# Unit matrix products without a reader in TensorE's waits behind the attentions, around the rotation and ahead of the third projections

## The chip, the cores and the metric

One Trainium2 chip, all 8 of its cores; each runs the same program on its own half of a batch element. The metric is the device time in microseconds (us) of the slowest core. A profiled execution gives the span of each core, and of every instruction the start and the duration; it also gives the granted clock of TensorE, which in this kernel is at one of two levels, 1.2 GHz (0.50) or 2.4 GHz (1.00).

## What is computed

Four blocks in a row on x (4 x 512 x 288, float32), each driven by a condition vector: L0, attention with 16 heads and a mixture of four experts; L1, a rotation of a 64-dimensional subspace; L2, attention with normalised queries and keys, and an MLP; L3, attention and an MLP. Cut to what matters:

```python
# L0, L2 and L3 (heads, biases and gates left out)
h = _modulate(_ln(x), sh_msa, sc_msa)
q, k, v = split(h @ w_qkv + b_qkv)
o = softmax(q @ k.T * hd ** -0.5) @ v
x = x + g_msa * (o @ w_proj + b_proj)
h = _modulate(_ln(x), sh_mlp, sc_mlp)
x = x + g_mlp * (gelu(h @ w1 + b1) @ w2 + b2)    # L0: four experts, two of them weighted per row
# L1
U, _ = jnp.linalg.qr(P); R = expm(A)              # A: skew, from the condition
z = x @ U
x = x + (z @ R - z) @ U.T
```

## The kernel before

A core holds 512 rows of x in SBUF as four tiles of 128 rows. In the program the attention and MLP blocks are layers 0, 1 and 2; the rotation stands between layers 0 and 1. In the last layer only the core's own 256 rows (two tiles) have queries and an MLP. Each engine has its own instruction list, written by hand in program order, and waits on semaphores; no scheduler changes the order. Matrix products run with weights and activations split into a high and a low part (`three`: seven products of 512, 288 or 256 columns for one 128-row result), a few in plain float32; the trace records a plain float32 product as two instructions, each with a weight load of its own. PSUM has 8 banks of 512 columns. `open_bank` waits until the last reader of the bank's earlier contents has signalled, `filled` is the reader's wait, `read` its signal.

What TensorE does around the places of the change, in its own order:

- Behind each attention the output projection ends (`project`, L589). `after_attention` (L776) then turns the normalised rows, tile by tile, with `rows_transposed` (L421): for each tile it waits for `row_normalised`, which is ready after VectorE has gated the projection, added it to x, taken the row statistics, and GpSimd has computed the root. A tile takes two whole transposes (L431) and three products with the identity 32 columns wide (L434). ScalarE then writes `h_full` and `h_high` for three chunks in turn (`modulated`, L1203 and L1204), VectorE the low part `h_low` (L1393), and the first products of `hidden` (L782, `three`, L442 to L446) wait for the chunks one by one.
- The rotation's last two tiles (loop at L886) run after the last expert: `rot_turned` (L851, three transposes) waits for x after the experts, ScalarE copies the result, `rot_into` (L858) multiplies by U, ScalarE copies again, `rot_back` (L866) multiplies by the rotation, and VectorE adds it to x and normalises the row (`rotated`). Then come four tiles of `rows_transposed(1, "T1", t)` and the row-wise projections of layer 1 (`project_rows`), which wait for the three chunks as `hidden` does.
- Ahead of layer 2 the last two tiles of `rows_transposed(2, "T1", t)` (loop at L902) stand behind the last MLP product of layer 1, and the projections `project_qk` of layer 2 behind them. These are the third projections of the title.

Bank 7 (`HH_BANK`) serves the small eigenvalue and rotation products and, in layers 1 and 2, a third of the score maxima; banks 4 and 5 serve the maxima, the projections and the MLP's output. The identity `eye` is the first 128 columns of the constant tile `first`. In the second half of layer 0's attention the kernel already issues products that nobody reads (`product_for_nobody`, L510).

Of the kernel before, what the change touches and what calls it, by code (L numbers as in the profile page):

```python
# [26 lines left out]
P = 128  # L27
B, N, C = 4, 512, 288
TB = N // P
# [179 lines left out]
def build(nc, dram, known=None):  # L209
    ctx = ExitStack()  # L210
    with ctx:
# [16 lines left out]
        eye, pick, before = first[:, 0:P], first[:, P:P + G], first[:, P + G:P + G + E * E]  # L228
# [74 lines left out]
        with ExitStack() as scope:  # L303
# [5 lines left out]
            turned = sb("turned", [D, D], F32, scope)  # L309
# [30 lines left out]
        def open_bank(pe, key, b):  # L340
            i = opened[b]
            opened[b] += 1
            book.banks[key] = (b, i)
            if i:
                pe.wait_ge(book.sem(f"bank_read_{b}"), i)
            return ps[:, b, :]

        def bank_filled(key):
            return book.sem(f"bank_filled_{book.banks[key][0]}"), 1
# [6 lines left out]
        def read(*key):  # L356
            return book.sem(f"bank_read_{book.bank_of(key)[0]}"), 1
# [47 lines left out]
        def _(pe):  # L405
# [16 lines left out]
            def rows_transposed(l, kind, t, last_t=TB - 1):  # L422

                if t == 0:
                    for c in range(NC3):
                        t_banks[c] = open_bank(pe, (l, kind, c), c)
                pe.wait_ge(*on("row_normalised", (l, kind, t)))
                for c in range(NC3):
                    o = t_banks[c][:, t * P:(t + 1) * P]
                    if c < 2:  # L430
                        done = nc.tensor.transpose(o, xhat[:, t, c * P:(c + 1) * P], eye)  # L431
                    else:
                        for r in range(0, R3, RS):
                            done = mmul(o[r:r + RS, :], xhat[:, t, 2 * P:C], eye, start=True, stop=True)  # L434
                    if t == last_t:
                        done.then_inc(*bank_filled((l, kind, c)))

            def three(out, w, h, stop=True, ready=lambda c: None):

                for c in range(2):  # L440
                    ready(c)
                    mmul(out, w[0][c], h[0][c], start=(c == 0), stop=False)  # L442
                    mmul(out, w[0][c], h[1][c], start=False, stop=False)  # L443
                    mmul(out, w[1][c], h[0][c], start=False, stop=False)  # L444
                ready(2)
                return mmul(out, w[0][2], h[0][2], start=False, stop=stop)  # L446
# [159 lines left out]
            def side(*slot):  # L606
                for item in SIDE.get(slot, ()):
                    {"gram": gram_product, "step": schur_row, "fix": fixing_product, "pivot": pivot_row, "turn": rotation_turned, "skew": skew_product,
                     "fold": fold_product, "norm": norm_moved, "series": series_product, "square": square_product,
                     "mods": lambda pair: mods(*pair)}[item[0]](item[1])  # L610
# [165 lines left out]

            def after_attention(l):
                side("after", l)
                for t in range(NQ[l] // P):
                    rows_transposed(l, "T2", t, NQ[l] // P - 1)  # L780

            def hidden(l, e):  # L782

# [63 lines left out]
            def rot_turned(t):  # L847
                bank = open_bank(pe, ("rT", t), SUMS)
                pe.wait_ge(*on("x_after_mlp", (0, E - 1, t)))
                for c in range(NC3):  # L850
                    done = nc.tensor.transpose(bank[0:CH, c * P:(c + 1) * P], x[:, t, c * CH:(c + 1) * CH], eye)  # L851
                done.then_inc(*bank_filled(("rT", t)))

            def rot_into(t):
                bank = open_bank(pe, ("rZ", t), HH_BANK)
                wait_read(pe, "rT", t)
                for c in range(NC3):
                    done = mmul(bank[0:D, 0:P], u_c[:, c, :], xT[:, t % 2, c, :], start=(c == 0), stop=(c == NC3 - 1))  # L858
                done.then_inc(*bank_filled(("rZ", t)))

            def rot_back(t):
                bank = open_bank(pe, ("rX", t), SIDE_BANK)
                wait_read(pe, "rZ", t)
                if t == 0:
                    wait_read(pe, "ROT")
                mmul(bank[:, 0:C], zT[:, t % 2, :], w_rot[:, :], start=True, stop=True).then_inc(*bank_filled(("rX", t)))  # L866
# [18 lines left out]
                    hidden_out(0, e, t, beside)  # L885
            for t in range(TB - 2, TB):  # L886
                rot_turned(t)
                rot_into(t)
                rot_back(t)
            for t in range(TB):  # L890
                rows_transposed(1, "T1", t)
            for t in range(TB):
                project_rows(1, "q", t)
                project_rows(1, "k", t)
# [5 lines left out]
            for t in range(TB):  # L900
                hidden_out(1, 0, t, () if t < 2 else (lambda: None, lambda t=t: rows_transposed(2, "T1", t - 2)))
            for t in range(TB - 2, TB):  # L902
                rows_transposed(2, "T1", t)
            attention(2)
            after_attention(2)
            hidden(2, 0)
# [1150 lines left out]
```

## Time and profile before

| | |
|---|---|
| time, median of 3 runs | 736.64 us (733.27, 736.97, 736.64) |
| time of the profiled execution | 731.36 us |
| its span on the slowest core (core 4) | 729.5 us, 1.9 us less than its time |
| spans of the other cores | 716.1 to 726.4 us |
| mean granted clock of TensorE, by core | 0.855 (core 4) to 0.867 |
| busy on core 4: TensorE, VectorE, ScalarE, GpSimd | 577.7, 399.5, 263.6, 180.5 us |

Times inside an execution are counted from the start of the span of the core in question. "Idle before" in a row of the timeline is the idle time of the engine just before the instruction, with the instruction that ended it. A granted clock between 0.50 and 1.00 is the mean over a stretch in which it changed. The end of a matrix product is modelled and includes the time in which its last results leave the array, so that neighbouring products overlap in the records.

### The profile page before, as it was taken

The numbers are of one execution on the slowest core, as the hardware profiler recorded it, in microseconds if no ns is written. First come the engines' busy times: TensorE is split into PE (matmuls) and PEld (weight loads), VectorE is DVE, ScalarE is ACT, GpSimd is POOL, SyncE is SP. The second block draws the span as 40 slices with busy tenths as digits, with TensorE's granted clock in tenths as the row PEclk, the third lists the DMA queues.
The fourth block names the chain that finished last, engine by engine and source line by source line (L and its number), as shares of the span: only waits on it lengthen the run. The fifth ranks groups of instructions, "written<-read, shape, count | busy, mean of one in ns | idle before, by whom it ended". The sixth has DMA issues, their size and how long they took to land.

```text
span 729.5 us, 8873 instructions; the slowest of 8 cores (716.1 to 729.5 us)
## 1 busy us (share of the span) xinstructions
PE 577.7 (79%) x2972; PEld 383.0 (53%) x2972; DVE 399.5 (55%) x1097; ACT 263.6 (36%) x429; POOL 180.5 (25%) x175
## 2 busy tenths in 40 slices
PE   3745888887988979899997986447999798648877
PEld 2423523333655757687775855233454487444447
DVE  5656867753344552766668445636762425437531
ACT  1400125432315501624517214202686370404743
POOL 5000013200013510453716213000241161201613
PEclk9975779987798955999999877568999999767989
DMA  8765311202211010150611300464111330541100
GB/s 205 207 214 138 83 33 42 66 1 66 91 53 31 12 62 1 40 165 1 201 38 49 108 7 12 166 179 121 40 61 43 108 98 7 170 134 34 43 1 16
DMA packets 30902, 57.38 MB, mean 79 GB/s; under 512 B 3238, under 2 KB 16554, under 8 KB 30858
## 3 DMA queue, kind: packets, MB, share of 16 engines
q1 hardware_dynamic: 26988, 50.17, 23.9%
q10 hardware_dynamic: 3870, 6.65, 2.7%
q8 instruction: 24, 0.39, 0.2%
q14 instruction: 20, 0.16, 0.1%
HBM read 45.63 MB, written 10.03 MB: 76 GB/s over the span
## 4 chain that ended last, share of the span: by engine, by line
PE 50%; DVE 25%; DMA 10%; issue 5%; ACT 5%; SPq 3%; POOL 1%; DVEq 1%; ACTq 0%
PE ps L558 6%; DVE mx L1433 5%; PE ps L538 5%; DMA qT<-q_parts 4%; PE ps L442 4%; PE ps L813 4%; PE ps L507 4%; PE ps L443 3%; PE ps L444 3%; PE ps L815 3%; PE ps L814 3%; PE ps L589 3%; DMA qT<-xhat 2%; DMA q_parts<-pT 2%; DVE w_l L1403 2%
## 5 line engine op out<-in xcount | busy, mean ns | idle before, releaser
L1433 DVE TENSOR_REDUCE mx<-ps 128x1 f32<-128x512 f32 x160 | 103.3, 685 | 58.8 <-PE ps L507 49.3
L1270 ACT ACTIVATE pT<-ps 128x512 f32<-128x512 f32 x160 | 89.9, 597 | 106.3 <-PE ps L538 100.7
L1093 POOL TENSOR_TENSOR w_l<-stage,w_h 128x1152 fp32r<-128x1152 f32 (+1 forms) x21 | 49.9, 2380 | 233.4 <-ACT w_h L1212 233.4
L507 PE MATMUL ps<-kT,qT 128*128 128x512 f32 x160 | 72.7, 489 | 36.6 <-DMA qT<-q_parts 32.1
L1099 POOL TENSOR_TENSOR hid_l<-hid,hid_h 128x512 fp32r<-128x512 f32 (+1 forms) x54 | 65.6, 1217 | 130.7 <-ACT hid_h L1309 130.1
L538 PE MATMUL ps<-qT,kT 128*128 128x512 f32 (+1 forms) x192 | 75.6, 436 | 9.4 <-DMA qT<-xhat 8.4
L813 PE MATMUL ps<-w_h,hid_h 128*128 128x288 f32 x198 | 67.8, 343 | 5.5 <-DVE w_l L1403 5.5
L1307 ACT ACTIVATE hid<-ps,b 128x512 f32<-128x512 f32 (+1 forms) x54 | 35.1, 650 | 79.0 <-PE ps L446 77.4
L814 PE MATMUL ps<-w_l,hid_h 128*128 128x288 f32 x198 | 62.8, 317 | 0.0
L815 PE MATMUL ps<-w_h,hid_l 128*128 128x288 f32 x198 | 62.8, 317 | 0.0
L558 PE MATMUL ps<-pT,vals 128*32 128x512 f32 (+1 forms) x384 | 60.8, 603 | 1.9 <-ACT pT L1270 1.5
L507 PEld LDWEIGHTS ps<-kT,qT 128*128 128x128 f32 x160 | 34.4, 221 | 52.5 <-issue 33.5
L538 PEld LDWEIGHTS ps<-qT,kT 128*128 128x128 f32 x192 | 36.7, 205 | 36.3 <-issue 26.8
L442 PE MATMUL ps<-h_high,w_h 128*128 128x512 f32 (+1 forms) x108 | 48.2, 446 | 5.4 <-ACT h_high L1204 4.7
L627 PE MATMUL ps<-schur,first 64*64 64x65 f32 x126 | 23.8, 277 | 32.6 <-DVEq L1625 28.4
L813 PEld LDWEIGHTS ps<-w_h,hid_h 128*128 128x128 f32 x198 | 41.1, 208 | 11.9 <-issue 10.1
L443 PE MATMUL ps<-h_low,w_h 128*128 128x512 f32 (+1 forms) x108 | 43.6, 403 | 0.0
L444 PE MATMUL ps<-h_high,w_l 128*128 128x512 f32 (+1 forms) x108 | 43.5, 403 | 0.0
L627 PEld LDWEIGHTS ps<-schur,first 64*64 64x64 f32 x126 | 13.9, 155 | 53.6 <-DVEq L1625 43.7
L814 PEld LDWEIGHTS ps<-w_l,hid_h 128*128 128x128 f32 x198 | 41.5, 210 | 0.1
L815 PEld LDWEIGHTS ps<-w_h,hid_l 128*128 128x128 f32 x198 | 41.4, 209 | 0.0
L1242 ACT ACTIVATE xhat<-ps 8x512 f32<-8x512 f32 (+3 forms) x15 | 7.7, 512 | 89.9 <-PE ps L523 89.9
(252 smaller groups left out, 1026.2 us busy)
## 6 DMA issues: line engine op xcount, KB each, us to landing
stage<-in_L_w SPq DMA_DIRECT2D x24, 576.0 KB, 4.1
mod_columns<-in_mod_columns SPq DMA_DIRECT2D x6, 864.0 KB, 7.2
kT<-k_parts SPq DMA_DIRECT2D x12, 432.0 KB
qT<-q_parts SPq DMA_DIRECT2D x8, 432.0 KB
k_parts<-pT ACTq DMA_DIRECT2D x6, 512.0 KB, 4.0
stage<-in_L_w_qkv SPq DMA_DIRECT2D x6, 432.0 KB, 3.3
stage<-in_L_w SPq DMA_DIRECT2D x6, 432.0 KB, 4.1
stage<-in_w_skew SPq DMA_DIRECT2D x6, 384.0 KB, 4.1
```

The source lines that it names most:

```text
L442: mmul(out, w[0][c], h[0][c], start=(c == 0), stop=False)
L443: mmul(out, w[0][c], h[1][c], start=False, stop=False)
L444: mmul(out, w[1][c], h[0][c], start=False, stop=False)
L507: mmul(bank, qT[:, g, j, t * P:(t + 1) * P], kT[:, g // 2, j, :], start=True, stop=True).then_inc(*bank_filled((l, "M", k)))
L538: done = mmul(bank[:, i * n:(i + 1) * n], kT[:, g // 2, h, kb * P:(kb + 1) * P], qT[:, g, h, 0:n], start=True, stop=True)
L558: done = mmul(av_bank[0][HP * j:HP * (j + 1), 0:n], vals[:, kb, HP * h:HP * (h + 1)], pT[:, step % 2, u * n:(u + 1) * n], start=(kb == 0), ...
L813: mmul(bank[:, 0:C], hi, w2_h[:, m, :], start=(m == 0), stop=False)
L814: mmul(bank[:, 0:C], hi, w2_l[:, m, :], start=False, stop=False)
L815: done = mmul(bank[:, 0:C], lo, w2_h[:, m, :], start=False, stop=(m == MH - 1))
L1099: gp.tensor_tensor(hid_l[:, m, 0:n], hid[m % 3][:, 0:n], hid_h[:, m, 0:n].bitcast(F32), ALU.subtract).then_inc(*sig("hidden_low", (l, e, m)))
L1270: run(pT[:, step % 2, j * N:(j + 1) * N], bank, ACT.Exp, scale=SCALE).then_inc(*read(l, "S", beat))
L1433: v.tensor_reduce(mx[g % 2][:, t * G + j:t * G + j + 1], bank, AX_X, ALU.max).then_inc(*read(l, "M", k))
```

## The change

A new function issues `n` products of the identity with itself, 128 x 128 in plain float32, into the first 128 columns of one PSUM bank. It waits for nothing but the bank. The last product but one signals the bank as filled, and the last one signals it as read, so that the next user of the bank goes on without another engine. Nothing reads the result. There are 88 such products, in 14 batches:

- behind each of the three attentions: 8 ahead of the transposes and 8 behind them;
- in the rotation of each of the last two tiles: 4 between `rot_turned` and `rot_into`, 4 between `rot_into` and `rot_back`, in bank 4;
- behind the last transposes of layer 1: 8;
- ahead of each of the last two tiles of the transposes of layer 2: 4, and 8 behind the last of them.

All but the rotation's go into bank 7. No instruction of another engine changes.

```diff
+            def products_for_nobody(key, n, b=HH_BANK):
+
+                bank = open_bank(pe, ("nobody",) + key, b)
+                for i in range(n):
+                    done = mmul(bank[:, 0:P], eye, eye, start=True, stop=True)
+                    if i == n - 2:
+                        done.then_inc(*bank_filled(("nobody",) + key))
+                done.then_inc(*read("nobody", *key))
+
...
             def after_attention(l):
                 side("after", l)
+                products_for_nobody(("before", l, "T2"), 8)
                 for t in range(NQ[l] // P):
                     rows_transposed(l, "T2", t, NQ[l] // P - 1)
+                products_for_nobody(("behind", l, "T2"), 8)
...
             for t in range(TB - 2, TB):
                 rot_turned(t)
+                products_for_nobody(("turned", t), 4, 4)
                 rot_into(t)
+                products_for_nobody(("into", t), 4, 4)
                 rot_back(t)
             for t in range(TB):
                 rows_transposed(1, "T1", t)
+                if t == TB - 1:
+                    products_for_nobody(("behind", 1, "T1"), 8)
...
             for t in range(TB - 2, TB):
+                products_for_nobody(("before", t), 4)
                 rows_transposed(2, "T1", t)
+            products_for_nobody(("behind", 2, "T1"), 8)
             attention(2)
```

TensorE's instructions behind the attention of layer 0, before and now (`first` holds the identity, `xhat` the normalised rows, `h_high` and `w_h` are operands of the first expert):

```order
L589 MATMUL ps<-w_proj,oT 128x288 x12
L431 MATMUL ps<-first,xhat 128x128 x2
L434 MATMUL ps<-first,xhat 32x128 x3
L431 MATMUL ps<-first,xhat 128x128 x2
L434 MATMUL ps<-first,xhat 32x128 x3
L431 MATMUL ps<-first,xhat 128x128 x2
L434 MATMUL ps<-first,xhat 32x128 x3
L431 MATMUL ps<-first,xhat 128x128 x2
L434 MATMUL ps<-first,xhat 32x128 x3
L442 MATMUL ps<-h_high,w_h 128x512
```

```order
L598 MATMUL ps<-w_proj,oT 128x288 x12
L442 MATMUL ps<-first 128x128 x8
L431 MATMUL ps<-first,xhat 128x128 x2
L434 MATMUL ps<-first,xhat 32x128 x3
L431 MATMUL ps<-first,xhat 128x128 x2
L434 MATMUL ps<-first,xhat 32x128 x3
L431 MATMUL ps<-first,xhat 128x128 x2
L434 MATMUL ps<-first,xhat 32x128 x3
L431 MATMUL ps<-first,xhat 128x128 x2
L434 MATMUL ps<-first,xhat 32x128 x3
L442 MATMUL ps<-first 128x128 x8
L451 MATMUL ps<-h_high,w_h 128x512
```

The rows `ps<-first` are the new products (L442 of the changed file); they stand ahead of the instructions that wait for the rows and for the chunks, and nothing else has moved.

TensorE's instructions of the rotation's last two tiles, before and now (`x` is turned, `u_c` holds U, `w_rot` the rotation):

```order
L866 MATMUL ps<-w_rot,zT 128x288
L851 MATMUL ps<-first,x 96x128 x3
L858 MATMUL ps<-xT,u_c 64x128 x3
L866 MATMUL ps<-w_rot,zT 128x288
L851 MATMUL ps<-first,x 96x128 x3
L858 MATMUL ps<-xT,u_c 64x128 x3
L866 MATMUL ps<-w_rot,zT 128x288
L431 MATMUL ps<-first,xhat 128x128 x2
```

```order
L877 MATMUL ps<-w_rot,zT 128x288
L862 MATMUL ps<-first,x 96x128 x3
L442 MATMUL ps<-first 128x128 x4
L869 MATMUL ps<-xT,u_c 64x128 x3
L442 MATMUL ps<-first 128x128 x4
L877 MATMUL ps<-w_rot,zT 128x288
L862 MATMUL ps<-first,x 96x128 x3
L442 MATMUL ps<-first 128x128 x4
L869 MATMUL ps<-xT,u_c 64x128 x3
L442 MATMUL ps<-first 128x128 x4
L877 MATMUL ps<-w_rot,zT 128x288
L431 MATMUL ps<-first,xhat 128x128 x2
```

Each batch of four stands in front of a product that waits for a copy by ScalarE.

## Rows read from the trace of the kernel before

**Rows 1.** The page's chain of waits, shares by engine.
```profile
PE 50%; DVE 25%; DMA 10%; issue 5%; ACT 5%; SPq 3%; POOL 1%; DVEq 1%; ACTq 0%
```
**Rows 2.** Spans and mean granted clock by core, the slowest core.
```profile
core 4: 729.5 us, clock 0.855
```
**Rows 3.** Windows behind layer 0's attention, core 4: length, engines' busy time, PEclk, DMA.
```profile
212.94:215.57 2.63, 0.00 (x0) 0.03 (x1) 2.59 (x9) 0.00 (x0) 0.43 (x2) 1.00 0.13 10
215.57:218.48 2.91, 2.90 (x32) 1.37 (x32) 1.05 (x3) 0.34 (x1) 1.10 (x3) 1.00 0.84 253
218.48:221.30 2.82, 0.89 (x4) 0.48 (x3) 1.03 (x2) 2.82 (x5) 0.00 (x0) 1.00 0.82 261
221.30:228.20 6.90, 6.55 (x17) 4.21 (x17) 2.19 (x8) 2.93 (x5) 1.28 (x1) 0.51 0.00 1
```
**Rows 4.** The other low stretches of core 4 as windows, the long one first.
```profile
258.90:289.60 30.70, 29.58 (x104) 22.74 (x104) 11.78 (x45) 2.93 (x5) 0.00 (x0) 0.50 0.02 7
438.20:446.60 8.40, 6.28 (x23) 5.67 (x24) 3.17 (x6) 4.07 (x7) 4.25 (x5) 0.50 0.08 22
583.20:586.60 3.40, 3.19 (x8) 2.33 (x9) 0.83 (x2) 1.77 (x4) 0.00 (x0) 0.50 0.21 57
620.70:627.50 6.80, 5.05 (x12) 3.62 (x13) 2.82 (x4) 4.23 (x7) 2.49 (x6) 0.50 0.11 29
706.10:712.90 6.80, 5.92 (x28) 4.82 (x29) 1.26 (x3) 4.60 (x10) 0.73 (x1) 0.50 0.01 2
```
**Rows 5.** The same place as rows 3 on core 1, its low stretch as a window.
```profile
209.50:219.70 10.20, 8.54 (x41) 4.18 (x41) 3.18 (x6) 4.32 (x7) 1.15 (x3) 0.50 0.47 143
```
**Rows 6.** Timeline of TensorE behind layer 0's attention: start, duration, instruction, idle before.
```profile
206.82 6.12 PE L589 MATMUL ps<-w_proj,oT 128*128 128x288 f32 x24
...
220.42 0.47 PE L442 MATMUL ps<-h_high,w_h 128*128 128x512 f32 x1 [1.93 <-ACT h_high L1204]
...
221.71 0.79 PE L442 MATMUL ps<-h_high,w_h 128*128 128x512 f32 x1 [0.35 <-DVE h_low L1393]
...
228.79 0.39 PE L442 MATMUL ps<-h_high,w_h 128*128 128x512 f32 x1
229.03 0.39 PE L443 MATMUL ps<-h_low,w_h 128*128 128x512 f32 x1
```
**Rows 7.** Timeline of TensorE in the rotation and ahead of layer 1's projections, core 4.
```profile
426.97 0.84 PE L858 MATMUL ps<-xT,u_c 96*64 96x128 f32 x6 [0.67 <-ACT xT L1342]
428.27 0.72 PE L866 MATMUL ps<-w_rot,zT 64*128 64x288 f32 x2 [0.45 <-ACT zT L1346]
...
430.12 1.51 PE L858 MATMUL ps<-xT,u_c 96*64 96x128 f32 x6 [0.67 <-ACT xT L1342]
432.08 1.30 PE L866 MATMUL ps<-w_rot,zT 64*128 64x288 f32 x2 [0.45 <-ACT zT L1346]
433.31 0.69 PE L431 MATMUL ps<-first,xhat 128*128 128x128 f32 x2
...
439.80 0.58 PE L442 MATMUL ps<-wqkv_h,h_high 128*128 128x288 f32 x1 [1.62 <-DVE h_low L1393]
```
**Rows 8.** Timeline of TensorE ahead of layer 2's projections and behind its attention, core 4.
```profile
618.56 0.44 PE L431 MATMUL ps<-first,xhat 128*128 128x128 f32 x2 [2.67 <-DVE xhat L1384]
...
619.70 0.44 PE L431 MATMUL ps<-first,xhat 128*128 128x128 f32 x2 [0.35 <-DVE xhat L1384]
...
622.45 0.77 PE L442 MATMUL ps<-h_high,wqkv_h 128*128 128x512 f32 x1 [1.96 <-DVE h_low L1393]
...
705.18 0.41 PE L431 MATMUL ps<-first,xhat 128*128 128x128 f32 x2 [3.55 <-DVE xhat L1384]
...
708.07 0.55 PE L442 MATMUL ps<-h_high,w_h 128*128 128x256 f32 x1 [0.89 <-ACT h_high L1204]
```
**Rows 9.** The stretch of rows 4's first line on core 0, its later part.
```profile
269.30:289.60 20.30, 20.02 (x116) 14.81 (x114) 11.34 (x40) 9.25 (x13) 4.64 (x4) 1.00 0.00 1
```
**Rows 10.** Timeline of TensorE in layer 0's first expert, its longest wait there, core 4.
```profile
259.60 0.45 PE L657 MATMUL ps<-schur,first 64*64 64x52 f32 x2 [3.89 <-DVEq L1661]
```

## The prediction

> **What bounds the kernel now.** I read the chain of waits first: TensorE holds half of it [rows 1], so what TensorE does faster can count. Then the clock by core: the slowest core ran at a mean of 0.855 of full speed [rows 2], the others between 0.857 and 0.867. So I looked for the stretches at 1.2 GHz that lie on the chain, and for what TensorE did before each.
>
> Behind layer 0's attention the reader sees all of it [rows 3]: TensorE idles 2.63 us while VectorE gates and normalises, does 2.9 us of transposes, is mostly idle again for 2.8 us, and is then granted half clock for 6.9 us, in which it is busy nearly all the time. That is the first expert, paid at half speed because of the waits ahead of it. The same pattern stands behind the other two attentions and ahead of the projections of layers 1 and 2 [rows 4], and it isn't core 4's alone: core 1 has 10.2 us at half clock at the first place, transposes included [rows 5]. So there are five places. This is what the change addresses: it fills the waits, and whether the clock then stays up is the question.
>
> **Prices.** A product of 512 columns steps at 0.24 us at full clock [rows 6] and 3.40 / 8 = 0.43 us at half [rows 4], a loss of 0.19 us each. By columns that is 0.105 us for 288 columns and 0.095 us for 256.
>
> The new product isn't in the trace before. It is two records of 128 columns in plain float32. The nearest row is the rotation's L858, also 128 columns in float32: six records in 0.84 us at full clock, 1.51 us at half [rows 7], which bounds a record from above at 0.14 and 0.25 us, since the last record's end is in it. From below: 24 records of 288 columns take 6.12 us [rows 6], so by columns 0.255 x 128 / 288 = 0.113 us, and twice that at half clock, 0.23 us. I take 0.115 us and 0.23 us, near the lower end, as in a batch the ends overlap: eight products cost 1.8 us (at most 2.2) at full clock and 3.6 us (at most 4.0) at half; four cost 0.9 and 1.8 us.
>
> **The batches where they hide.** Ahead of the transposes, 1.8 us lie in waits for VectorE of 2.63 us in layer 0, the same in layer 1, and 3.55 us in layer 2 [rows 3, 8]: no cost, even at 2.2 us. Behind the transposes, 1.8 us lie in waits of 1.93, 1.62 and 1.96 us for ScalarE and VectorE in layers 0, 1 and 2 [rows 6, 7, 8]; layer 1's MLP is as layer 0's. Nothing there either, at full clock. The banks cost nothing: their readers finished before, and the next opener waits for TensorE's own signal. No DMA, no other queue is touched.
>
> **The batches that stick out.** Behind layer 2's attention the wait is only 0.89 us [rows 8]: 0.9 us late. Between the last two tiles ahead of layer 2's projections, 0.9 us stand in a wait of 0.35 us: 0.55 us late. In the rotation the batches of 0.9 us stand in waits of 0.67 and 0.45 us [rows 7]: 0.7 us a tile at most, and 0.3 us at least, as the modelled ends of the products before are counted as busy; I take 0.5, that is 1.0 us for both tiles. The late one then is ScalarE's copy, next VectorE's normalisation.
>
> **The gains, core 4, if the clock stays up.**
> - Layer 0's expert: 17 records in the low stretch [rows 3], four of them small ones, so 13 x 0.19 = 2.5 us.
> - Layer 1's MLP: 7.5 x 0.19 = 1.4 us [rows 4]; the first seven products wait chunk by chunk, as in layer 0 (0.35 us for the second chunk [rows 6]), so I take 1.0.
> - Rotation and layer 1's projections: the rotation's second tile 1.51 - 0.84 and 1.30 - 0.72, together 1.25 us; four tiles of transposes 439.80 - 1.62 - 433.31 = 4.87 us [rows 7] against 2.91 us at full clock [rows 3], of which I take 1.0, since the fourth tile waits for the last row; of 23 products of 288 columns [rows 4] the last 16 aren't held by chunks, 16 x 0.105 = 1.7. Less the 1.0 above: 3.0 us (1.5 on a core that fell later, 4 at the most).
> - Layer 2's projections: of 12 products [rows 4] five aren't held by chunks, 1.0 us, less 0.55: 0.5.
> - Layer 2's MLP: 20 products of 256 columns, 1.9 us, less 0.5 for chunks, plus 0.5 for a tile of transposes at full clock, less 0.9: 1.0.
>
> Sum 8.0 us. The profiled execution took 731.36 us, its span 729.5 and 1.9 around it; it would take 723.4. It lies 5.3 us below the median of the runs, so against the median the same sum gives 736.6 - 8.0 = **728.6 us**. The difference between executions has a cause in the trace that the change doesn't touch: core 4 has a stretch of 30.7 us at half clock in dense work [rows 4], of which core 0 has the last 20 us at full clock [rows 9]; how long such a stretch lasts differs by core and execution.
>
> **Does the clock stay up?** For it: on core 4 the clock is 1.00 through 2.63 us of idling and 2.91 us of transposes, whose one operand is the identity, and falls only after the next sparse 2.8 us [rows 3]. Work with the identity thus seems to count, and the new products leave there under 1 us of idling in one piece. Weakest are the two places of layer 2: four products leave 2.67 - 0.9 = 1.8 us idle, eight leave 3.55 - 1.8 = 1.75 us [rows 8]. If only these two fail, their 1.5 us are gone and 1 to 2 us more are lost, so the gain is 4.5 to 5.5 us.
>
> The Trainium skill's page "TensorE: Matmul & The Clock Gate" (Part 4, PE-mode transpose) says that transposes do not bring the full clock in as other products do. Core 4's clock through its transposes speaks against it here [rows 3]; by that rule the time would be that of the first rival below.
>
> **Rivals.**
> 1. *The clock falls all the same, and the products run at half speed in TensorE's own queue.* Identity times identity, or the transposes between two batches, may count for too little. Then eight products of 3.6 us stand in the waits of 1.93 (twice), 1.62, 1.96 and 0.89 us [rows 6, 7, 8] and delay what is behind them by 1.7 + 1.7 + 2.0 + 1.6 + 2.7 = 9.7 us; the rotation's four batches of 1.8 us overrun by 7.2 - 2.24 = 5.0; the one between two tiles by 1.45. Of these 16 us some 3 are taken back, as later chunks come late anyway. 736.6 + 13 = 750 us. It decides from two of the five places: 8 x 3/5 gained is about 13 x 2/5 lost. Against it, the row above. Chance 0.08, two of them near no change.
> 2. *The gain is given back to other engines.* TensorE waits 3.89 us for VectorE's chain in the first expert [rows 10]; if that chain doesn't start earlier, layer 0's 2.5 us are gone. VectorE's chain over the heads of layer 1 could take another 1.5, and layer 2's places fail: 2 to 4 us remain, 733 to 735 us. For it, VectorE is 25% of the chain [rows 1]; against it, before that wait the chain runs through TensorE and ScalarE. Chance 0.15.
> 3. *Layer 2's places fail alone*: 731.5 us. Chance 0.17.
>
> **How the numbers follow.** My forecast, all or nearly all places hold, has 0.60. About 0.5% (3.7 us) is what a measurement of this kernel can tell from no change. Faster by more takes the forecast and the third rival, 0.77; no change the second rival and the mild part of the first, 0.17; slower 0.06. The range: below, the fastest run less the gain of a core with longer low stretches, 733.3 - 12 = 721.5; above, the second rival with an unlucky execution, 736.5.
>
> **What would show it.** Right: at each of the five places TensorE's granted clock is 1.00 from the projection's end through the first ten products, and these step at 0.24 us; batches of eight take about 1.8 us; the waits ahead of the transposes are unchanged in length from the projection to the first transpose; mean clock up from 0.855 to about 0.88. Wrong: batches of 3.6 us, products of 0.43 us behind them, the first product after a batch without any wait, or an unchanged span with a higher clock, which would be the second rival.

## The result and the profile after

| | before | after |
|---|---|---|
| median | 735.49 us, 4 runs (733.27 to 736.97) | 725.55 us, 3 runs (725.11 to 726.80) |
| ratio, 95% interval | | 0.9886, 0.9842 to 0.993 |
| profiled execution, its longest span | 731.36 us, 729.5 us | 725.11 us, 723.2 us |
| mean span of the 8 cores | 723.0 us | 718.0 us |

The change is faster by 1.1%, that is 8.4 us of 735.5, with an interval from 5 to 12 us. A fourth run after took 746.39 us, with the cores of one die at a lower clock; such runs are left out of the medians, ranges and ratios here and below.

The clock by core (these are two of eight rows; core 4 was the slowest before [rows 2]):

```profile
core 4: 723.0 us, clock 0.877
...
core 6: 723.2 us, clock 0.882
```

The chain of waits by engine, the answer to [rows 1]: TensorE's share of the chain is smaller, as it should be if its work there ran faster (this is core 6, the slowest core now).

```profile
PE 46%; DVE 26%; DMA 11%; issue 6%; ACT 6%; SPq 3%; POOL 1%; DVEq 1%; ACTq 0%
```

Windows, first of core 4 and then of core 0 (length; busy time and count of TensorE's products, its weight loads, VectorE, ScalarE, GpSimd; granted clock; DMA). The first four are the place of [rows 3]:

```profile
core 4: us, PE busy (x) PEld busy (x) DVE busy (x) ACT busy (x) POOL busy (x), PEclk, DMA share, GB/s
213.94:216.99 3.05, 2.20 (x19) 1.98 (x17) 2.60 (x9) 0.00 (x0) 0.80 (x3) 1.00 0.10 11
216.99:219.83 2.84, 2.84 (x33) 1.37 (x33) 1.05 (x3) 0.27 (x1) 1.09 (x3) 1.00 0.71 228
219.83:221.83 2.00, 2.00 (x19) 1.88 (x17) 0.69 (x1) 2.00 (x4) 0.00 (x0) 1.00 0.96 340
221.83:227.00 5.17, 4.48 (x18) 2.60 (x17) 2.30 (x6) 3.16 (x5) 0.54 (x1) 1.00 0.11 27
583.40:595.60 12.20, 12.20 (x61) 10.87 (x60) 3.13 (x3) 8.22 (x13) 8.06 (x7) 0.81 0.43 134
611.78:616.76 4.98, 4.98 (x35) 4.26 (x33) 1.06 (x2) 2.59 (x4) 0.00 (x0) 0.66 0.15 41
...
core 0: us, PE busy (x) PEld busy (x) DVE busy (x) ACT busy (x) POOL busy (x), PEclk, DMA share, GB/s
583.40:595.60 12.20, 12.20 (x68) 10.70 (x67) 3.64 (x5) 8.83 (x14) 9.01 (x7) 1.00 0.47 134
```

Behind layer 0's attention TensorE now idles 0.85 us ahead of the transposes instead of 2.63, and by the rows not at all behind them, where 1.93 us stood; the first expert has clock 1.00 where it had 0.51 [rows 3]. The row of 611.78 is different: between the last two tiles ahead of layer 2's projections the clock fell all the same. The rows of 583.40, with a third level of 0.81, are taken up at the end.

TensorE's timeline on core 4: behind layer 0's attention, in the rotation, ahead of layer 2's projections, and behind layer 2's attention (start, duration, instruction; idle before, with what ended it). L442 is the new product, two records each.

```profile
214.19 1.95 PE L442 MATMUL ps<-first 128*128 128x128 f32 x16
216.99 0.41 PE L431 MATMUL ps<-first,xhat 128*128 128x128 f32 x2 [0.85 <-DVE xhat L1401]
...
219.83 2.05 PE L442 MATMUL ps<-first 128*128 128x128 f32 x16
221.83 0.48 PE L451 MATMUL ps<-h_high,w_h 128*128 128x512 f32 x1
...
223.13 0.51 PE L451 MATMUL ps<-h_high,w_h 128*128 128x512 f32 x1 [0.35 <-DVE h_low L1410]
...
224.44 0.49 PE L455 MATMUL ps<-h_high,w_h 96*128 96x512 f32 x1 [0.34 <-DVE h_high L1410]
...
231.73 0.32 PE L666 MATMUL ps<-schur,first 64*64 64x61 f32 x2 [0.52 <-DVEq L1678]
...
259.15 0.31 PE L666 MATMUL ps<-schur,first 64*64 64x52 f32 x2 [3.88 <-DVEq L1678]
...
418.59 0.53 PE L862 MATMUL ps<-first,x 128*96 128x128 f32 x3
418.96 1.06 PE L442 MATMUL ps<-first 128*128 128x128 f32 x8
419.95 0.87 PE L869 MATMUL ps<-xT,u_c 96*64 96x128 f32 x6
420.75 1.16 PE L442 MATMUL ps<-first 128*128 128x128 f32 x8
421.84 0.75 PE L877 MATMUL ps<-w_rot,zT 64*128 64x288 f32 x2
422.52 0.53 PE L862 MATMUL ps<-first,x 128*96 128x128 f32 x3
...
608.23 1.05 PE L442 MATMUL ps<-first 128*128 128x128 f32 x8
611.07 0.44 PE L431 MATMUL ps<-first,xhat 128*128 128x128 f32 x2 [1.78 <-DVE xhat L1401]
...
611.78 2.08 PE L442 MATMUL ps<-first 128*128 128x128 f32 x8
613.65 0.64 PE L431 MATMUL ps<-first,xhat 128*128 128x128 f32 x2
...
701.65 2.05 PE L442 MATMUL ps<-first 128*128 128x128 f32 x16
703.45 0.36 PE L451 MATMUL ps<-h_high,w_h 128*128 128x256 f32 x1
...
704.69 0.39 PE L455 MATMUL ps<-h_high,w_h 96*128 96x256 f32 x1 [0.26 <-DVE h_high L1410]
```

Read them in pairs. Ahead of layer 0's transposes 0.85 us of the wait is left, so that batch costs nothing. Behind them the expert starts 2.00 us after the batch, and from the first transpose to the expert's first product pass 4.84 us (216.99 to 221.83), against 4.85 before (215.57 [rows 3] to 220.42 [rows 6]); the second and third chunks still make the expert wait (0.35 and 0.34 us). So that batch costs nothing either. In the rotation no wait is left at all: there the batches overrun. At 611.78 four products take 1.87 us to the next instruction, half clock. At 701.65 eight take 1.80.

**Five stretches.** To compare cores and kernels I measured the time between the same two instructions on TensorE, start to start, on all 8 cores: *S0, S1, S2* from the last projection product of the attention of layer 0, 1, 2 to the fifth (S2: eighth) closing product of the MLP behind it, the one over the third chunk's 96 rows that ends each group of seven; *R* from the last expert product to the eighth closing product of layer 1's projections, with the rotation in it; *P2* from layer 1's last MLP product to the fifth closing product of layer 2's projections. "Held" means no time below full clock in the stretch.

| us | S0 | R | S1 | P2 | S2 |
|---|---|---|---|---|---|
| before, mean of 8 cores | 21.95 | 25.49 | 18.97 | 15.81 | 16.34 |
| after, mean | 19.79 | 24.89 | 17.13 | 15.48 | 14.41 |
| after, cores that held | 8 | 5 | 8 | 4 | 8 |
| after, where held | 19.79 | 24.13 | 17.13 | 15.02 | 14.41 |
| core 4: before, after | 21.68, 19.79 | 26.64, 24.13 | 17.95, 17.12 | 15.60, 16.04 | 15.88, 14.41 |

The means fall by 2.16 + 0.60 + 1.84 + 0.33 + 1.93 = 6.9 us. Nothing in these five stretches explains the rest of the 9.9 us between the medians; the ratio's interval includes 6.9. Nor does all of it arrive: the mean span fell by 5.0 us. Of the missing 1.9 us, 1.1 lie ahead of the first place, which the change does not touch, and 0.8 in the rest of layer 1's MLP, at the clock of 0.81.

Is the clock paid back elsewhere? By the clock records of the traces the mean core spent 49.1 us at half clock in these stretches before and 2.8 us after; in all that lies between and behind them it was 80.5 and 82.0 us.

### The profile page after: what moved, and what is told of

It is laid out like the page before. It is cut to its first block, busy times and chain, and to the rows that moved or that the text cites. A ratio compares the mean times of both kernels' runs of the same rounds, so it can differ in the third digit from the quotient of the medians.

```text
span 723.2 us, 9225 instructions; the slowest of 8 cores (712.5 to 723.2 us)
## 1 busy us (share of the span) xinstructions
PE 574.8 (79%) x3148; PEld 389.8 (54%) x3148; DVE 404.1 (56%) x1097; ACT 263.3 (36%) x429; POOL 180.9 (25%) x175
## 4 chain that ended last, share of the span: by engine, by line
PE 46%; DVE 26%; DMA 11%; issue 6%; ACT 6%; SPq 3%; POOL 1%; DVEq 1%; ACTq 0%
PE ps L567 6%; DVE mx L1450 5%; PE ps L547 5%; DMA qT<-q_parts 4%; PE ps L516 4%; PE ps L824 3%; PE ps L451 3%; PE ps L598 3%; DMA qT<-xhat 3%; DMA q_parts<-pT 3%; PE ps L826 3%; PE ps L825 3%; PE ps L452 3%; PE ps L453 2%; DVE w_l L1420 2%
## 5 line engine op out<-in xcount | busy, mean ns | idle before, releaser
L547 PE MATMUL ps<-qT,kT 128*128 128x512 f32 (+1 forms) x192 | 77.8, 448 | 10.6 <-DMA qT<-xhat 9.8
L824 PE MATMUL ps<-w_h,hid_h 128*128 128x288 f32 x198 | 65.8, 332 | 5.5 <-DVE w_l L1420 5.5
L825 PE MATMUL ps<-w_l,hid_h 128*128 128x288 f32 x198 | 60.9, 308 | 0.0
L826 PE MATMUL ps<-w_h,hid_l 128*128 128x288 f32 x198 | 60.9, 307 | 0.0
L567 PE MATMUL ps<-pT,vals 128*32 128x512 f32 (+1 forms) x384 | 58.5, 579 | 1.9 <-ACT pT L1287 1.5
L451 PE MATMUL ps<-h_high,w_h 128*128 128x512 f32 (+1 forms) x108 | 45.3, 419 | 0.7 <-DVE h_low L1410 0.7
L453 PE MATMUL ps<-h_high,w_l 128*128 128x512 f32 (+1 forms) x108 | 41.6, 385 | 0.0
L452 PE MATMUL ps<-h_low,w_h 128*128 128x512 f32 (+1 forms) x108 | 41.4, 384 | 0.0
L825 PEld LDWEIGHTS ps<-w_l,hid_h 128*128 128x128 f32 x198 | 39.9, 201 | 0.1
L826 PEld LDWEIGHTS ps<-w_h,hid_l 128*128 128x128 f32 x198 | 39.6, 200 | 0.0
```

Source lines behind the costliest of these rows:

```text
L547: done = mmul(bank[:, i * n:(i + 1) * n], kT[:, g // 2, h, kb * P:(kb + 1) * P], qT[:, g, h, 0:n], start=True, stop=True)
L567: done = mmul(av_bank[0][HP * j:HP * (j + 1), 0:n], vals[:, kb, HP * h:HP * (h + 1)], pT[:, step % 2, u * n:(u + 1) * n], start=(kb == 0), ...
L824: mmul(bank[:, 0:C], hi, w2_h[:, m, :], start=(m == 0), stop=False)
L825: mmul(bank[:, 0:C], hi, w2_l[:, m, :], start=False, stop=False)
L826: done = mmul(bank[:, 0:C], lo, w2_h[:, m, :], start=False, stop=(m == MH - 1))
```

## Experiments

Theory: the waits behind the attentions lower the clock, and any work of TensorE in them keeps it up; what products cost beyond the waits is their own time. Rivals: transposes, or work like them, cannot hold the clock (the rule of the Trainium skill's page in the prediction); the clock elsewhere pays it back; the gain comes from the batches around the rotation and layer 2's projections.

### The two halves of the change

The first kernel keeps only the six batches at the attentions, the second only the other eight.

```diff
-                products_for_nobody(("turned", t), 4, 4)
...
-                products_for_nobody(("into", t), 4, 4)
...
-                if t == TB - 1:
-                    products_for_nobody(("behind", 1, "T1"), 8)
...
-                products_for_nobody(("before", t), 4)
...
-            products_for_nobody(("behind", 2, "T1"), 8)
```

> Only the six batches around the transposes behind the three attentions are kept; the rotation's, the one behind layer 1's transposes and those ahead of layer 2's projections are gone. Theory (the gain is the clock at these three places): from the last product of the projection to the fifth closing product of the MLP (the eighth in the last layer) 19.8, 17.1 and 14.4 us on every core, as with the whole change; rotation and layer 2's projections back at half clock, from the last expert product to the eighth closing product 24.0 to 26.7 us, from the last MLP product of layer 1 to the fifth closing product of layer 2's projections 15.3 to 16.1. Sum against the kernel before: 2.0 + 1.8 + 2.0 = 5.8 us less, ratio about 0.992. Rival (the rotation's batches carry the gain): ratio 0.997 or more. Also: a granted clock of 0.81 in layer 1's MLP again on several cores, as it is there that all cores now run dense at full clock.

Measured: 725.57 us, ratio 0.9908 (0.9874 to 0.9942). S0 is 19.79 and S1 17.13 us on all 8 cores; S2 14.40 on six and 15.35 on two. R stays at a mean of 25.97 us, P2 at 15.40. No core shows the clock of 0.81, which was expected here.

```diff
-                products_for_nobody(("before", l, "T2"), 8)
...
-                products_for_nobody(("behind", l, "T2"), 8)
```

> The complement: the batches in the rotation, behind layer 1's transposes and ahead of layer 2's projections alone. Theory: the three places behind the attentions fall to half clock again, 21.7 to 21.9, 18.0 to 19.4 and 15.8 to 16.9 us; rotation 24.1 us where the clock holds, 25.9 to 26.7 where it doesn't, which is no better on average than before; layer 2's projections 15.0 to 16.0. Against the kernel before 0 to 2 us less, ratio 0.997 to 1.000. Rival (the rotation's batches carry the gain): 0.992. No granted clock of 0.81, as the cores come to layer 1's MLP at half clock at different times.

Measured: 729.41 us, ratio 0.9973 (0.9943 to 1.0003). S0, S1 and S2 are about as before (means 21.92, 18.47 and 16.11); R is 24.13 on seven cores (mean 24.36), P2 15.02 on seven (mean 15.09).

So most of the gain is made at the attentions, and the halves are independent: each changes its own stretches only. The other half is worth 0 to 0.6% by its interval, and by its stretches 1.1 + 0.7 = 1.8 us on the mean core.

### Transposes in place of the products

Each product becomes two transposes of the identity, so that a batch has as many records of 128 columns as before.

```diff
+                n = 2 * n
...
-                    done = mmul(bank[:, 0:P], eye, eye, start=True, stop=True)
+                    done = nc.tensor.transpose(bank[:, 0:P], eye, eye)
```

> Each product of a batch is replaced by two transposes of the identity, one record of 128 columns each, so a batch has as many records as before. Theory (transposes count for the clock as products do): the same as the whole change, 19.8, 17.1 and 14.4 us behind the attentions, clock 1.00 there on all cores. Rival (the rule that transposes don't bring the full clock in): the clock falls at the three places, 21.7 us or more, 18.0 or more, 15.8 or more.

Measured: 724.13 us in one run. S0 is 19.79 and S1 17.13 us on all cores, S2 14.42 on six (15.20 and 15.26 on the others), R 23.96 on six. On core 4 behind layer 0's attention (windows: batch and the wait left, transposes, batch, the expert):

```profile
210.93:213.73 2.80, 1.91 (x17) 1.70 (x16) 2.60 (x9) 0.00 (x0) 0.55 (x3) 1.00 0.03 1
213.73:216.57 2.84, 2.84 (x32) 1.37 (x33) 1.05 (x3) 0.27 (x1) 1.09 (x3) 1.00 0.76 178
216.57:218.58 2.01, 1.97 (x20) 1.76 (x17) 0.69 (x1) 2.01 (x4) 0.00 (x0) 1.00 1.00 378
218.58:225.00 6.42, 5.74 (x23) 3.62 (x24) 3.14 (x10) 4.32 (x7) 1.28 (x1) 1.00 0.15 36
```

For some 7.6 us TensorE issues nothing but transposes, and between them the twelve narrow products with the identity (L434), 1.4 us of the second window; then clock 1.00 through the expert. The Trainium skill's page "TensorE: Matmul & The Clock Gate" (Part 4, PE-mode transpose) has it that full clock does not engage for transposes. For holding a clock that is already full, in float32, this run does not bear that out: in layers 0 and 1 what the transposes hold is the same as what products hold, to 0.01 us. That transposes alone would do is not shown, as the narrow products stand between the two batches.

### How many products are enough

```diff
+                n = 2
```

> All 14 batches stay in place with two products each instead of eight or four, the least that keeps the signals. Theory (it is the filling of the waits that counts, not where the banks are opened or signalled): clock as in the kernel before, behind the attentions 21.6 to 21.9, 18.0 to 19.4, 15.8 to 16.9 us; ratio 0.997 to 1.003. Rival (few products are enough): 19.8, 17.1, 14.4 us and 0.989.

Measured: 728.07 us, ratio 0.995 (0.9925 to 0.9975), better than the range expected for no effect. S0 is as before on every core (mean 21.78). But S1 has a mean of 17.83 (18.97 before, 17.13 with eight), and S2 15.33 (16.34 and 14.41). So two products are worth nothing in layer 0 and about half of the gain behind the other two attentions (a little less than half against the 18.47 and 16.11 of the run without these batches): how much must be filled depends on the place.

### One batch of the two at each attention

First without the eight products behind the transposes, then without the eight ahead of them.

```diff
-                products_for_nobody(("behind", l, "T2"), 8)
```

> The whole change without the batches behind the transposes of the three attentions; the ones ahead of them stay. Theory (a stretch with too little work lowers the clock, wherever it begins; ahead of the transposes the idle stretch is the longer one): the clock falls on some cores only, and where it falls it does so later than before, in the MLP's first products: 19.8 to 21.5 us, 17.1 to 18.5, 14.4 to 16.0, means half way between before and the whole change. Rival (the batch behind is what counts, as it stands right before the products that gain): as before, 21.8, 19.0 and 16.3 us.

Measured: 726.66 us in one run. S0 is 21.35 to 21.76 us on seven cores and 19.80 on one, as the rival had it; S1 has a mean of 17.69 and S2 15.82, between theory and rival.

```diff
-                products_for_nobody(("before", l, "T2"), 8)
```

> The whole change without the eight products ahead of the transposes of each attention; those behind the attention stay. It is the complement of the run without the batches behind. If it takes both waits to lower the clock and one filled wait is enough to hold it, layer 0's stretch from the last projection to the fifth closing product is 19.6 to 20.0 us on all cores, layer 1's 17.0 to 17.3, layer 2's 14.3 to 14.6. If both batches are needed: layer 0's is 21.3 to 23.0 us on most cores (as before, 21.7 to 21.9, or more, for the products behind would then run at half clock, 3.6 us instead of 1.8), layer 1's 17.8 to 19.4, layer 2's 15.4 to 17. Time 723 to 726 us by the first, 726 to 733 by the second.

Measured: 728.84 us in one run. S0 is 21.34 to 21.38 us on six cores and 19.80 on two; S1 has a mean of 18.02, S2 16.37. On core 0 the clock falls in the empty wait: the transposes run at 0.50, the clock rises during the batch behind them, and the expert is at full clock again from its first product (windows: wait, the last transposes, batch):

```profile
207.00:211.30 4.30, 1.66 (x8) 1.00 (x6) 2.86 (x10) 0.00 (x0) 1.97 (x6) 0.92 0.11 7
211.80:215.74 3.94, 3.94 (x31) 1.47 (x25) 0.43 (x1) 0.61 (x1) 0.34 (x1) 0.50 1.00 309
215.74:218.34 2.60, 2.60 (x19) 2.60 (x17) 1.09 (x2) 2.60 (x5) 0.00 (x0) 0.67 0.26 63
```

Either wait alone lowers the clock on most cores, in each of the three layers. Both must be filled; then S0 and S1 held on all 8 cores in every run with the eight and eight of the change. S2 did not quite: it held on 22 of 24 cores in the three runs of the whole change.

### Twice as many

```diff
-                products_for_nobody(("before", l, "T2"), 8)
+                products_for_nobody(("before", l, "T2"), 16)
...
-                products_for_nobody(("behind", l, "T2"), 8)
+                products_for_nobody(("behind", l, "T2"), 16)
```

> Sixteen products instead of eight ahead of and behind each attention, the rest as in the whole change. It prices a product past the waits. If the price is the measured 1.80 us per eight products at full clock, and the waits there were already filled: the stretch from layer 0's last projection to its fifth closing product of 96 rows, 19.79 us in the whole change, becomes 21.6 to 23.4 us (1.8 us behind the attention, and up to 1.8 us more ahead of it where the wait for the normalised tile leaves less than that), layer 1's 17.13 us becomes 19.0 to 20.7, layer 2's 14.41 us 16.0 to 18.0. The rival, that products are free as long as the clock holds: all three stay within 0.4 us. The clock stays at 1.00 in these stretches on all cores by either. Time 729 to 736 us by the first, 723 to 727 by the rival.

Measured: 729.64 us in one run; S0, S1 and S2 held on all cores: S0 20.91, S1 18.26, S2 15.66 us, that is 1.12, 1.13 and 1.25 us more than in the change. Both expectations missed the stretches; the first had the sign right and the size too high. The timeline of core 4 in layer 0 shows why:

```profile
214.79 3.73 PE L442 MATMUL ps<-first 128*128 128x128 f32 x32
218.36 0.38 PE L431 MATMUL ps<-first,xhat 128*128 128x128 f32 x2
...
221.17 3.84 PE L442 MATMUL ps<-first 128*128 128x128 f32 x32
224.77 0.48 PE L451 MATMUL ps<-h_high,w_h 128*128 128x512 f32 x1
...
226.26 0.40 PE L455 MATMUL ps<-h_high,w_h 96*128 96x512 f32 x1
```

Sixteen products take 3.60 us, twice 1.80. Ahead of the transposes they take 3.57 us where 2.80 passed in the change: 0.77 late. Behind them 3.60 instead of 2.00: 1.60 late. Then the first closing product comes 1.49 us after the expert's first one, where the change needs 2.61: the chunks are all there, and 1.12 us is taken back. 0.77 + 1.60 - 1.12 = 1.25, less 0.03 in the transposes; 1.12 is left at the stretch's end. A late product costs what remains behind the *last* of the chunks, not behind the first.

### The rotation

The change without its four batches inside the rotation:

```diff
-                products_for_nobody(("turned", t), 4, 4)
-                products_for_nobody(("into", t), 4, 4)
```

> The whole change without the four batches inside the rotation; the one behind layer 1's transposes stays. Theory (inside the rotation the batches both hold the clock and delay the chain): without them a tile is back at 3.15 us at full clock, but the clock falls in the rotation or the transposes on some cores, as before, and the batch behind the transposes then runs at half speed; 22.6 us where the clock holds, 25 to 27 where not, mean 24.5 to 25.5 against 24.9 with them. Rival (they only delay): 22.6 to 23.0 us on all cores. The other four places as with the whole change.

Measured: 725.41 us in one run; R is 23.14 to 25.66 us, mean 24.86, and the clock fell on all 8 cores. With the four batches R is 24.13 where held, and it held on 20 of 24 cores in the three runs of the whole change: the batches hold the clock on most cores and then cost most of what they bring.

### Batches cut to their waits

Three and two products in the rotation instead of four and four; ten and two ahead of layer 2's projections instead of four and four; fourteen and four behind the last attention instead of eight and eight. The kernel of the change ran beside it.

```diff
-                products_for_nobody(("before", l, "T2"), 8)
+                products_for_nobody(("before", l, "T2"), 8 if l < 2 else 14)
...
-                products_for_nobody(("behind", l, "T2"), 8)
+                products_for_nobody(("behind", l, "T2"), 8 if l < 2 else 4)
...
-                products_for_nobody(("turned", t), 4, 4)
+                products_for_nobody(("turned", t), 3, 4)
...
-                products_for_nobody(("into", t), 4, 4)
+                products_for_nobody(("into", t), 2, 4)
...
-                products_for_nobody(("before", t), 4)
+                products_for_nobody(("before", t), 10 if t == TB - 2 else 2)
```

> Batches fitted to their waits: in the rotation 3 and 2 instead of 4 and 4, ahead of layer 2's projections 10 and 2 instead of 4 and 4, behind the last attention 14 ahead of the transposes and 4 behind them instead of 8 and 8. Theory (batches longer than their wait delay the chain by the excess, and the excess is all that the rotation's batches cost): a rotation tile takes 3.93 us with the change and 3.15 without any batch; with 3 and 2 products it is 3.2 to 3.4, so the rotation 22.9 to 23.2 us where the clock holds; layer 2's projections 14.5 to 14.7; the last MLP 14.4. Against the whole change 1.5 to 2 us less, ratio to the kernel before about 0.986. Rival (fewer products let the clock fall in the rotation): rotation 25 us or more on most cores, no better than the whole change.

> The whole change again, beside the next one on the same chip. 19.8, 17.1 and 14.4 us behind the attentions on every core; rotation 24.1 us where the clock holds, 25.9 to 26.7 where it falls in the projections behind it; layer 2's projections 15.0, or 15.9 to 16.0 where the clock falls between the last two tiles. Ratio 0.985 to 0.992. The granted clock of 0.81 in layer 1's MLP was in the first profile of this kernel on six cores; if it belongs to this kernel it is there again, if it is a matter of the execution it may not be.

Then both once more, on another occasion:

> The fitted batches a second time, to see whether the clock behind the rotation and ahead of layer 2's projections holds on every core again, and what they are worth beside the whole change on the same chip. If fitting the batches to the waits is what holds the clock: the stretch from the last expert product to the eighth closing product of layer 1's projections is 22.8 to 22.9 us on 8 cores again, the one from layer 1's last MLP product to the fifth closing product of layer 2's projections 14.5 to 14.6, and the time is 1.5 to 3 us below the whole change's. If the first time was luck: one to three cores lie 1.5 us or more above these, and the time is within 1.5 us of the whole change's.

> The whole change beside the fitted batches. If a fall of the clock behind the rotation and ahead of layer 2's projections is a chance of each execution and core: the first stretch is 24.13 us on five or more cores and 25.9 or more on the others, the second 15.02 on four or more and 15.3 to 16.1 on the others; layers 0 to 2 behind their attentions are 19.79, 17.13 and 14.41 us on nearly all cores. Ratio to the kernel before 0.985 to 0.991.

| | us (range) | ratio to before | R held | P2 held |
|---|---|---|---|---|
| fitted | 721.34 (719.80 to 722.84) | 0.9847 (0.9807 to 0.9886) | 8 | 8 |
| the change beside it | 723.04 (721.34 to 727.05) | 0.9874 (0.9829 to 0.9919) | 8 | 5 |
| fitted, again | 723.73 (721.80 to 727.68) | 0.988 (0.9846 to 0.9914) | 8 | 8 |
| the change beside it | 725.90 (723.67 to 727.14) | 0.9909 (0.988 to 0.9937) | 7 | 6 |

R is 22.87 and P2 14.57 us on every core of both fitted runs, against 24.13 and 15.02 at best with the change: 1.26 + 0.45 = 1.7 us, and more where the clock fell. The fitted kernel's median is 1.7 and 2.2 us below the change's. The ranges overlap, so the time alone would not show it; the stretches do. Its timeline on core 4, in the rotation and between the last two tiles of layer 2:

```profile
418.44 0.53 PE L862 MATMUL ps<-first,x 128*96 128x128 f32 x3
418.81 0.83 PE L442 MATMUL ps<-first 128*128 128x128 f32 x6
419.64 0.84 PE L869 MATMUL ps<-xT,u_c 96*64 96x128 f32 x6
420.41 0.71 PE L442 MATMUL ps<-first 128*128 128x128 f32 x4
421.05 0.75 PE L877 MATMUL ps<-w_rot,zT 64*128 64x288 f32 x2
421.73 0.44 PE L431 MATMUL ps<-first,xhat 128*128 128x128 f32 x2
...
601.67 2.39 PE L442 MATMUL ps<-first 128*128 128x128 f32 x20
604.51 0.44 PE L431 MATMUL ps<-first,xhat 128*128 128x128 f32 x2 [0.44 <-DVE xhat L1401]
...
605.23 0.71 PE L442 MATMUL ps<-first 128*128 128x128 f32 x4
605.77 0.38 PE L431 MATMUL ps<-first,xhat 128*128 128x128 f32 x2
```

A tile of the rotation takes 421.73 - 418.44 = 3.29 us instead of 3.93, and ahead of layer 2's first tile 0.44 us of idling is left instead of 1.78. Behind the last attention the other split changes nothing (14.41 us). That P2 holds because of the new split is well supported: 16 of 16 cores, against 15 of 24 with the change and 41 of 64 in all eight profiles with four and four products. Whether it is the longer first batch or the shorter second one was not separated; the idling that went says the first. That R holds because of the fit is not supported as well: with the change's batches it held on 48 of 56 cores in seven profiles.

## Why the prediction came out as it did

The forecast was 8.0 us off the median, 728.6 us, by keeping the clock up in five places. It was right in direction, in mechanism at the three attentions, on most cores around the rotation and on half of them ahead of layer 2's projections, and near in sum: 8.4 us by the ratio, 6.9 by the stretches, 5.0 by the mean span. Part of that nearness is luck, as the steps show:

- **The clock.** Shown. Where the batches were taken out the clock fell again in the same stretches; where transposes took their place it held in layers 0 and 1. The first rival, that identity work counts for too little, fell with the change itself: the clock is 1.00 behind all three attentions on all 8 cores. One sign named as wrong did show: the rows of the first products behind the batches, at 221.83 and 703.45, have no idle time. By the starts 0.20 us of slack is left at the first (2.00 less 1.80) and none at the second.
- **Price of a product.** 0.115 us a record and 1.8 us for eight: measured 1.80 at full clock (701.65 to 703.45). At half clock, four were to take 1.8 us and took 1.87. To the next instruction, four at full clock took 0.99 to 1.09 us instead of 0.9.
- **Batches that hide.** Ahead of the transposes and behind them in layer 0, right: the 4.84 us from the first transpose to the expert's first product are what they were.
- **Rotation's overrun.** Mis-sized. I took 0.5 us a tile with a bound of 0.7; it is 422.52 - 418.59 = 3.93 us a tile against 3.15 before, 0.78. The first batch overran by 0.16 us, the second by 0.59: between `rot_into` and `rot_back` now pass 421.84 - 419.95 = 1.89 us, and 1.30 before [rows 7]. The bound came from 0.9 us for four, and the step to the next product was longer.
- **Layer 0's expert: 2.5 us, measured 1.89 on core 4.** Two errors. Of the 13 products four belong to chunks and gained only 0.4 us together; I allowed for that in layer 1's MLP and not here. By the start of the expert's fourth product group TensorE had gained 2.2 us, and 0.3 of it went back to VectorE: the wait behind that group is 0.52 us (231.73), and was 0.22. The second rival is true to that extent. Its main claim is false: the long wait of 3.89 us [rows 10] is 3.88 now (259.15), and from the first transpose to its end pass 42.2 us instead of 44.0, so VectorE's chain came forward with the rest. But later in the experts more is lost: from the last projection product to the last expert product the median core takes 204.9 to 206.4 us, on average 205.8, in the eight profiles with an S0 of 19.79, and 206.8 to 207.1 in the three with neither batch or with two products each. So about 1.1 of the 2.2 us arrive there, and what takes the rest is not shown.
- **Layer 1's MLP: 1.0, measured 0.83** on core 4, whose clock had been low there for less time than on most others; the mean core gained 1.84.
- **Rotation and layer 1's projections: 3.0, measured 2.51** on core 4, the difference being the overrun. But the three cores that had needed only 24.02 us before, the text's "1.5 on a core that fell later", gained nothing: core 3 now takes 24.13 us, the overrun of 1.56 us and the clock being worth the same, and cores 0 and 1 take 25.92 and 26.67. On cores 0 and 7 the clock still fell, in layer 1's projections, behind waits for the second and third chunk. On core 1 TensorE waited 2.20 us there for VectorE (0.42 on core 4), and the clock fell only after that.
- **Layer 2's projections: 0.5, measured -0.44 on core 4.** Here the third rival happened, on half of the cores: four products left 1.78 us idle (611.07), the clock fell in the next tile, and the batch between the tiles then took 1.87 us. The prediction called this its weakest place. The four cores where the clock held gained 0.57 to 1.10.
- **Last MLP: 1.0, measured 1.47.** This place, which the prediction called weak as well, held on all 8 cores (7 of 8 in each repeat). Its batch of 1.8 us in a wait of 0.89 us was charged with 0.9 us; at 704.69 the third chunk still makes TensorE wait 0.26 us, so nothing of it was late.
- **The sum.** On core 4 the five stretches gave 6.3 us of the 8.0, and the span 6.5. The overrun, layer 0 and layer 2's projections missed downwards, the last MLP upwards. That stretches and span agree on core 4 is chance. Between layer 0's fifth closing product and the last expert product it took 190.66 us before and 183.95 after, 6.7 less, as its long half-clock stretch of 30.7 us [rows 4] lasted 10.2 us (260.2 to 270.4); no run shows that the change causes this. The other parts, the one ahead of the first place, both later attentions and the MLP at 0.81, took back 6.5 us. That the medians moved by 9.9 us is not in the five stretches either. Two repeats put the ratio at 0.9874 and 0.9909.

Left open: why the clock fell behind the rotation on some cores and not on others with the same instructions, and why two products were enough behind some attentions.

## What to carry to other kernels

Where the chain runs through TensorE and the clock falls behind a wait, work without a reader in *every* wait of that place can hold it; filling one of two waits kept 2.3 or 1.9 us of the 5.9 behind the three attentions. Size each batch to its own wait and no more, measure the wait to the last operand that arrives rather than the first, and charge a batch with the step to the next instruction. Judge such a change by stretches on all cores: a gain of 2 us a place is plain there and barely visible in the time. Then look at what arrives at the end: here 5.0 of 6.9 us on the mean core.

## What the runs showed that I had not expected

A third level of the clock. In the execution after, in layer 1's MLP, cores 2 to 7 ran at 0.81 for 11 to 15 us (the windows of 583.40: core 4 at 0.81, core 0 at 1.00), and the stretch from layer 1's last projection to its last MLP product took 41.4 to 41.8 us there and 40.5 to 40.6 on cores 0 and 1. It cost about 1 us. The two repeats of the change do not show it (40.5 to 40.6 us on all cores), and the run without the products ahead shows it at other places, at the end of core 4 and early on core 6:

```profile
712.00:726.00 14.00, 10.47 (x73) 10.22 (x72) 2.75 (x6) 3.30 (x8) 3.45 (x5) 0.81 0.06 21
...
134.60:158.50 23.90, 20.40 (x98) 9.93 (x90) 17.13 (x49) 10.04 (x18) 3.32 (x3) 0.81 0.11 34
```

On core 6 of that run the first new product comes at 220.16 us. So the level can come without the new products. The other twelve profiles, the one of the kernel before among them, do not show it.
